# Two layers of graph attention on one core: when a group's input is loaded and transposed

## What was changed

SyncE issued the four transfers of a group's input together in slot 0. Now it issues part 0 there, part 1 behind the store of slot 0, part 2 once the scores of slot 1 are computed, and part 3 at the top of slot 1, once the exponentials of slot 1 are done. VectorE transposed two quarters in slot 0 and two in slot 1, before the slot's last add_diff. Now it transposes all four in slot 1, two before that add_diff and two behind it. VectorE's split_y now stands ahead of the late splits of v and of mix_bias, and its late weight splits stand ahead of the transposes; ScalarE's late weight splits, and in plain slots its splits of x, take other places in its order.

```diff
--- before.py
+++ after.py
@@ -122,7 +122,7 @@
 
 def transposed(k, p):
 
-    return ((0, 1), (2, 3))[p] if k < LAST - 1 and p < 2 else ()
+    return (0, 1, 2, 3) if k < LAST - 1 and p == 1 else ()
 
 
 def v_tiles(k, p):
@@ -356,10 +356,10 @@
                     sp.dma_start(x_in[SQ * i:SQ * (i + 1), blocks],
                                  group[i][:, blocks]).then_inc(x_in_loaded if half else first_x_loaded, 16)
 
-            def load_x_in(layer, n):
+            def load_x_in(layer, n, parts=range(4)):
 
                 group = (hidden if layer else x).rearrange("(t b r) (i f) -> i r t b f", b=P // SQ, r=SQ, i=4)
-                for i in range(4):
+                for i in parts:
                     src = group[i][:, bass.ds(n - layer * LAYER_PAIRS, PAIRS)].rearrange("r t b f -> r (t b) f")
                     sp.dma_start(x_in[SQ * i:SQ * (i + 1)], src).then_inc(x_in_loaded, 16)
 
@@ -423,6 +423,10 @@
             def stage(k):
                 n, layer = PAIRS * k, int(k >= STAGES)
                 for p in range(PAIRS):
+                    if p == 1 and k < LAST - 1:
+
+                        sp.wait_ge(exp_done, n + 2)
+                        load_x_in(int(k + 2 >= STAGES), n + 2 * PAIRS, (3,))
 
                     if k == 0 and p >= 1 and p < 3:
 
@@ -474,7 +478,7 @@
                             sp.wait_ge(xT_ready, KT * (k + 2))
                         else:
                             sp.wait_ge(x_lo_done, x_count(k + 1, T4))
-                        load_x_in(int(k + 2 >= STAGES), n + 2 * PAIRS)
+                        load_x_in(int(k + 2 >= STAGES), n + 2 * PAIRS, (0,))
                     if not (k == 0 and p < 3) and not (k == LAST and p == 3):
                         if k == STAGES and p == 3:
 
@@ -487,6 +491,12 @@
 
                         sp.wait_ge(normed_done, n + p - 1)
                         store(int(n + p - 2 >= LAYER_PAIRS), n + p - 2, (p + 2) % 4)
+
+                    if k < LAST - 1 and p == 0:
+                        load_x_in(int(k + 2 >= STAGES), n + 2 * PAIRS, (1,))
+
+                        sp.wait_ge(scores_ready, n + 2)
+                        load_x_in(int(k + 2 >= STAGES), n + 2 * PAIRS, (2,))
 
             for k in range(2 * STAGES):
                 stage(k)
@@ -956,20 +966,20 @@
                 if seven and within:
                     save_chain(r, 2)
                     split_next(p == 3, T2, T3, T1)
+                if eight:
+                    for m in range(2):
+                        save_plain(r, m)
+                if (k, p) in LATE:
+                    split_pair(*LATE[k, p])
                 if seven:
                     save_chain(r, 3)
                     split_next(p == 3, T4)
-                if eight:
-                    for m in range(2):
-                        save_plain(r, m)
-                    split_next(p == 2, T2, T3)
-                    split_next(p == 3, T1, T4, B11, B21)
                 if pair > 0:
                     split_y(pair - 1)
                 for half in LATE_V.get((k, p), ()):
                     split_v(1, half)
-                if (k, p) in LATE:
-                    split_pair(*LATE[k, p])
+                if eight:
+                    split_next(p == 3, T1, T4, B11, B21)
                 if seven:
                     split_next(p == 3, B22)
                 for t in within:
@@ -977,6 +987,7 @@
                 if seven:
                     split_next(p == 3, B12)
                 if eight:
+                    split_next(p == 2, T2, T3)
                     split_next(p == 3, B12, B22)
                 for t in behind:
                     save_values(group + t)
@@ -1003,9 +1014,10 @@
 
             def transpose_x(group, fts):
 
-                dve.wait_ge(x_in_loaded, 64 * (group + 1))
-                dve.wait_ge(x_lo_done, x_count(group - 1))
                 for ft in fts:
+                    if ft == 0:
+                        dve.wait_ge(x_in_loaded, 64 * (group + 1))
+                        dve.wait_ge(x_lo_done, x_count(group - 1))
                     nc.vector.transpose(xT[:, ft, :].rearrange("p (b t) -> p b t", t=SQ),
                                         x_in[:, :, SQ * ft:SQ * (ft + 1)]).then_inc(xT_ready, 1)
 
@@ -1173,19 +1185,19 @@
                     add_diff(r, 1)
                 if pair >= 2:
                     normalise(pair - 2)
-                if transposed(k, p):
-                    transpose_x(k + 2, transposed(k, p))
+                if (k, p) in LATE:
+                    split_pair(*LATE[k, p])
+                transpose_x(k + 2, transposed(k, p)[0:2])
                 if seven:
                     add_diff(r, 0)
+                transpose_x(k + 2, transposed(k, p)[2:4])
+                if pair > 0:
+                    split_y(pair - 1)
                 for half in LATE_V.get((k, p), ()):
                     split_v(1, half)
                 if k == 1 and p >= 2:
                     dve.wait_ge(mixed_raw_loaded, 16)
                     mix_bias(1, (2 * p - 4, 2 * p - 3))
-                if pair > 0:
-                    split_y(pair - 1)
-                if (k, p) in LATE:
-                    split_pair(*LATE[k, p])
                 if pair + 1 < ALL_PAIRS:
                     shift_scores(pair + 1)
                 if (k, p) == MIX_SLOT:
```

## What the kernel has to compute

```python
def layer(x, Wqkv, bqkv, Wproj, bproj, adj):      # x: (128, 64, 512) f32
    b, n, e = x.shape; h, dh = 16, 32
    qkv = (x @ Wqkv + bqkv).reshape(b, n, 3, h, dh)
    q, k, v = jnp.transpose(qkv, (2, 0, 3, 1, 4))
    mask = adj + jnp.eye(n, dtype=adj.dtype) > 0
    s = jnp.einsum('bhnd,bhmd->bhnm', q, k) / sqrt(32)
    attn = softmax(jnp.where(mask[None, None], s, finfo.min), axis=-1)
    y = jnp.einsum('bhnm,bhmd->bhnd', attn, v)
    return merge_heads(y) @ Wproj + bproj
x = layernorm(x + layer(x, *L0, adj))
x = layernorm(x + layer(x, *L1, adj))
```

## Baseline

| | before |
|---|---|
| time, median of 3 (us) | 1899.74 |
| time of the profiled execution (us) | 1901.98 |
| span of its profile (us) | 1900.2 |
| TensorE busy (us, share) | 1787.6 (94%) |
| VectorE busy | 1473.5 (78%) |
| ScalarE busy | 903.5 (48%) |
| GpSimd busy | 803.8 (42%) |
| mean granted TensorE clock | 0.973 |
| queue of the data transfers, share of the 16 DMA engines | 24.0% |

### Profiler output for the unedited kernel

The page is one execution under the profiler, slowest core; times in us unless marked ns, Lnnn a source line. Parts: engine busy times, 40 slices in busy tenths (PEclk is TensorE's granted clock), DMA queues, the critical chain, the costliest instruction groups (busy, mean ns, idle before and its releaser), DMA issues.

```text
span 1900.2 us, 58460 instructions
## 1 busy us (share of the span) xinstructions
PE 1787.6 (94%) x25572; PEld 1541.5 (81%) x25572; DVE 1473.5 (78%) x1969; ACT 903.5 (48%) x1689; POOL 803.8 (42%) x772
## 2 busy tenths in 40 slices
PE   7889999999999999999898999999999999999986
PEld 5677888888888888887776788888888888888875
DVE  4778787887787878887767877887778888878775
ACT  5444544554544545554444454554455555445432
POOL 1335544355543545551226445553335554343511
PEclk9999999999999999999999999999999999999997
DMA  9132222222212222212322222221222221222110
GB/s 211 35 79 58 61 59 62 58 63 63 52 46 63 61 64 57 64 46 61 101 68 69 67 57 65 61 57 41 63 57 64 62 63 38 60 63 63 35 46 35
DMA packets 124524, 118.63 MB, mean 62 GB/s; under 512 B 8816, under 2 KB 88688, under 8 KB 124272
## 3 DMA queue, kind: packets, MB, share of 16 engines
q1 hardware_dynamic: 123632, 113.85, 24.0%
q10 hardware_dynamic: 640, 1.05, 0.3%
HBM read 81.31 MB, written 33.55 MB: 60 GB/s over the span
## 4 chain that ended last, share of the span: by engine, by line
PE 60%; DVE 12%; POOL 12%; DMA 7%; issue 6%; ACT 2%; SPq 1%; DVEq 0%; POOLq 0%; ACTq 0%
PE acc L540 18%; PE acc L688 13%; PE acc L597 12%; POOL x_lo L1265 9%; PE acc L667 4%; DMA x_in<-in_x 4%; PE acc L569 4%; PE att L642 4%; PE att L629 3%; DMA x_in<-hidden 3%; DVE row_max L1064 2%; DVE probs L1058 2%; SPq L364 1%; POOL x_res L1223 1%; DVE yT_lo L1083 1%
## 5 line engine op out<-in xcount | busy, mean ns | idle before, releaser
L540 PE MATMUL acc<-x_hi,wqk_hi 128*128 128x256 f32 x1568 | 464.9, 296 | 10.7 <-DVE x_res L1092 7.0
L1230 POOL TENSOR_TENSOR var_eps<-mean_var,epsilon 128x1 f32<-128x1 f32 x128 | 24.3, 190 | 1022.2 <-DVE mean_var L1098 1022.2
L540 PE MATMUL acc<-x_lo,wqk_hi 128*128 128x256 f32 x1568 | 442.9, 282 | 0.0
L540 PE MATMUL acc<-x_hi,wqk_lo 128*128 128x256 f32 x1568 | 440.6, 281 | 0.0
L540 PEld LDWEIGHTS acc<-x_hi,wqk_hi 128*128 128x128 f32 x1568 | 295.6, 189 | 33.9 <-issue 12.5
L540 PEld LDWEIGHTS acc<-x_lo,wqk_hi 128*128 128x128 f32 x1568 | 295.8, 189 | 9.6 <-issue 0.2
L540 PEld LDWEIGHTS acc<-x_hi,wqk_lo 128*128 128x128 f32 x1568 | 296.5, 189 | 0.0
L873 ACT ACTIVATE partial<-acc,bias_qkv 128x256 f32<-128x256 f32 x336 | 158.4, 471 | 239.1 <-PE acc L540 229.4
L1083 DVE TENSOR_TENSOR yT_lo<-acc,yT_hi 128x512 fp32r<-128x512 f32 x128 | 88.4, 691 | 225.1 <-ACT yT_hi L903 225.1
L887 ACT ACTIVATE v_rows<-acc 64x256 f32<-64x256 f32 x496 | 187.3, 378 | 144.3 <-PE acc L597 140.0
L688 PE MATMUL acc<-wvp_hi,yT_hi 128*128 128x512 f32 x512 | 215.4, 421 | 22.0 <-DVE yT_lo L1083 18.0
(11 more groups left out here) (90 smaller groups left out, 3440.4 us busy)
## 6 DMA issues: line engine op xcount, KB each, us to landing
x_res<-in_x SPq DMA_DIRECT2D x64, 256.0 KB, 3.6
hidden<-x_res SPq DMA_DIRECT2D x64, 256.0 KB, 2.0
x_in<-hidden SPq DMA_DIRECT2D x64, 256.0 KB, 4.9
x_res<-hidden SPq DMA_DIRECT2D x64, 256.0 KB, 3.4
out<-x_res SPq DMA_DIRECT2D x64, 256.0 KB, 2.0
x_in<-in_x SPq DMA_DIRECT2D x60, 256.0 KB, 5.3
w_raw<-in_L_gnn_Wqkv SPq DMA_DIRECT2D x96, 64.0 KB, 2.0
w_raw<-in_L_gnn_Wqkv SPq DMA_DIRECT2D x16, 128.0 KB, 5.5
```

The source lines that it names most:

```text
L540: last = nc.tensor.matmul(bank, w[:, e, kk, P * j:P * (j + 1)], xs[:, e, kk, :], start=(e in (A11, A12, S3) and kk == 0 and i == 0), stop= ...
```

## Timing with the edit

Change in run time: -0.4%.

| | before | after |
|---|---|---|
| median (us), 20 runs each | 1902.14 | 1894.58 |
| lowest to highest (us) | 1894.92 to 1910.03 | 1885.44 to 1901.07 |
| profiled execution, its span (us) | 1901.98, 1900.2 | 1885.44, 1883.7 |
| TensorE busy (us, share of the span) | 1787.6 (94%) | 1778.2 (94%) |
| mean granted TensorE clock | 0.973 | 0.979 |

The ratio after to before is 0.996, with a 95% interval of 0.9945 to 0.9975: the change makes the kernel 7.6 us faster. The forecast was 1856 us, 44 us under the 1900 us that it started from.

What follows compares the result with a forecast made beforehand. The prediction took TensorE, busy for 94% of the span, to bound the kernel. Its terms summed as 1900 - 14 - 28 - 2 = 1856 us, with 1828 to 1888 us as the range.

Steps and rivals of the forecast that it cites:

- the first term: In slot 0 of nearly every group, attend's wait for add_diff goes once no transposes stand there: 14 us gained of 16.5 us.
- the largest: In scores, spaced parts of the load leave gaps for the instruction fetch and shorten the stops: 28 us gained, half of 56.
- The reading behind the term: In slot 1, the two further transposes fall into the 1.69 us in which VectorE waits ahead of split_y.
- a stop with the slow clock behind it: In scores, each stop costs about 1.9 us plus 1.4 us of slow clock, 3.3 us; 17 stops cost 56 us.
- the new order of split_y and the splits: On VectorE, split_y ahead of the late splits and mix_bias shortens part of project's 18.0 us of waits: 2 us gained.
- The way named for slower: In slot 1, part 3 lands 1.5 us late and holds add_diff and attend in 28 groups: 42 us, 1926 us; slower 0.08.

## Review

### Why the prediction was wrong

The forecast was 1856 us from 1900 us, 44 us faster, as the sum of three gains: 14, 28 and 2 us. The change brought 7.6 us (1902.14 to 1894.58 us, ratio 0.996). The direction was right, the first term was right for the transposes by themselves, and the largest failed.

**The main cause of what was gained: the transposes left slot 0.** The prediction took 14 us for attend's waits on add_diff, 16.5 us in total before. With the transposes alone moved, these waits fell to 2.0 us and the kernel took 1882.51 us beside 1898.29 us, 15.8 us less (ratio 0.9921, interval 0.9898 to 0.9943). The reading behind the term was right too: the second two transposes fit into VectorE's idle time ahead of split_y, of which 0.48 us was left where it was 1.69 us. In the whole change the same waits fell to 10.3 us only, 6.2 us less, because the moved weight splits put three long ones in their place.

**The step that failed: spaced parts shorten the stops in scores.** The prediction put 28 us on it, half of an estimated 56 us, from a stop that stood 10 us behind the issue of the four parts. It took nearness in time for a cause, and the half was a guess. The parts were not in the way: they landed 4.8 us behind their issue (median), and in the last microsecond ahead of the instruction fetch at that stop no packet began. After the change the stops in scores sum to 33.1 us, where they were 31.9 us. In nine groups of layer 0 the six of them stand before the same matmuls of a run of 64, with 55, 37, 19, 1, 56 and 38 of them left, before and after; below, x55 is the stop with 55 left. With layer 0's data cut to a sixteenth they stayed, 11.25 us for six of them. With three wide matmuls put ahead of scores they came three matmuls earlier in the run and all stops in scores summed to 23.8 us. So they belong to a place in TensorE's instruction stream and to the dense run of short matmuls around it. The size of the cost was about right: the prediction took 3.3 us for a stop with the slow clock behind it, and the clock fell behind 13 of the 17.

**What a stop is: the fetch of the next instructions.** The instruction queue moved 203 packets of 16.4 KB. In the eight traces there are 146 stops in scores, and every one ended 1.19 to 1.60 us behind the end of such a packet. Their places follow from the packets as well. By an estimate from the trace of the kernel before, a packet holds the instructions of 126 matmuls (25,572 in 203 packets) and a group has 810 matmuls (7,290 in nine groups): 13 packets are then 18 matmuls more than two groups, and 6 packets 54 fewer than one. The counts fell by 18 every two groups, and rose by 55 over the one group. What sets the start of a fetch where no data are in the way stays open.

**The spaced load costs, since its part 1 stands in the way of a fetch.** Issued behind the store of slot 0, it runs at the time of the fetch. At x37, x19 and x1 the packet began within 0.04 us of the last of these data in the changed kernel, and the three stops summed to 8.02 us. In the four traces with the load as one burst, no data were in flight when the packet began, and the three summed to 5.83 to 6.73 us. With the bytes cut to a sixteenth they summed to 6.47 us. So data can lengthen a stop, by about 0.7 us each here. At these stops of the kernel before none held up the fetch, and spacing the four parts had nothing to free. All traces side by side, where six stops are those from x55 to x38, nine groups the time between these two, and the change of layer the time from that x38 to the next stop at x38, all in us:

| kernel | transposes | load | weight splits | six stops | nine groups | change of layer |
|---|---|---|---|---|---|---|
| before | slots 0, 1 | burst | behind | 9.90 | 505.9 | 238.1 |
| new orders of the splits alone | slots 0, 1 | burst | ahead | 9.94 | 508.0 | 244.6 |
| transposes alone | slot 1 | burst | behind | 7.90 | 496.5 | 236.5 |
| change, load as one burst | slot 1 | burst | ahead | 9.46 | 496.8 | 238.3 |
| the change | slot 1 | spaced | ahead | 11.46 | 501.4 | 240.8 |
| change, weight splits back | slot 1 | spaced | behind | 12.76 | 502.5 | 233.2 |

Here "behind" and "ahead" say where the late weight splits stand to the slot's last add_diff. The moved transposes gain 9 us over the nine groups, and the spaced load gives back some 5 us. In layer 1, from the stop at x38 to that at x17 near the end, it shows no cost: 749.1 and 747.6 us with the spaced load, 750.6 and 748.4 us with the burst. With the four parts issued together and all else as changed the kernel took 1890.08 us beside 1903.60 us (ratio 0.9917, interval 0.9885 to 0.995, against 0.9945 to 0.9975 for the change: the two just touch).

**The weight splits ahead of add_diff cost.** The prediction booked 2 us of gain for the new order of split_y and the splits, and saw no loss in the splits. Project's waits on split_y fell by 0.8 us, and at the start of layer 1 the splits made attend wait 3.48 and 2.83 us. With them back behind split_y the kernel took 1887.19 us beside 1903.60 us (ratio 0.992, interval 0.9892 to 0.9948), and the stretch around the change of layer took 233.2 us instead of 240.8. In the table each kernel with the splits ahead takes longer there than the like one with them behind, by 1.7 to 7.6 us. With the new orders of the splits alone the kernel took 1891.33 us beside 1898.29 us, which does not fit a pure cost; what they bring elsewhere is open.

**A wait can hide a stop.** Before, attend in one group of layer 1 waited 1.59 us for add_diff, and no stop followed in scores. After, there is no such wait, and scores stops instead:

```profile
1172.27 0.85 PE L667 MATMUL acc<-probsT,v_rows 64*32 64x64 f32 x64 [1.59 <-DVE qk L1051]
```

```profile
1167.50 0.75 PE L639 MATMUL att<-qk 32*64 32x64 f32 x45 [1.56 <-issue]
```

The first row is of the kernel before, the second of the changed one. That group gave back nearly all of its wait.

**The way named for slower did not come.** The prediction feared that part 3, issued behind the exponentials, would land late in each of 28 groups, 42 us in all. VectorE's transposes from the third group on waited 3.8 us in all for the input, 8.4 us before.

The two costs do not add up exactly: undoing either alone gives a ratio of 0.992, and undoing both gives 0.9921. With runs of one kernel spread over 10 us or more, differences of 3 us between these variants are not resolved by their times.

### What to carry to other kernels

Before a stop without a visible cause is put down to traffic, count where it stands in the run of instructions, and look at the packets of the instruction queue around it: a stop before the same instruction in every variant has its place from the stream, and what is in flight can only change its length. A transfer moved to a quiet time can land on such a fetch. Work moved off one slot should go into idle time that the rows show in another, and whatever is moved along with it should be timed by itself; here one part of the change carried all of the gain and the others took half of it back. An order that is free in the steady stretch can still hold up the critical engine in the few slots where a layer begins.

### What the runs showed of the hardware

- TensorE's scores stop for 0.2 to 3.1 us at fixed places of the stream, and each time go on 1.2 to 1.6 us behind the end of an instruction packet of 16.4 KB, which took 0.9 to 1.7 us. Attend and scores are 128 short matmuls in about 1.65 us. Three wide matmuls between them, 0.7 us of work, shortened the stops by about 1 us each. The Trainium skill, "Runtime: NRT & Kernel Launch", section "Instruction fetch mechanics", says that each sequencer fetches its stream ahead in blocks of 16 KiB while it executes, and that crossing a block is mostly hidden. The profile agrees on the blocks: 3.33 MB in 203 packets is 16.4 KB each. At the dense runs of this kernel they are not hidden, as the stops in scores sum to 33.1 us.

```profile
q8 instruction: 203, 3.33, 0.8%
```

- An instruction packet can be held up by data. Where a store and a part of the input, 0.52 MB, were in flight ahead of it, it began within 0.04 us of their end in the changed kernel, and the stop at x37 lasted 3.10 us; where the bytes were a sixteenth the same stop lasted 2.28 us.
- Short idle times of TensorE cost more than themselves where the granted clock falls behind them. In the kernel before, the mean clock of 4 us, taken from 0.6 us behind the end of a stop, was 0.50 to 0.68 behind 13 of the 15 stops of 1.63 us or more, between the levels of 1.2 and 2.4 GHz, and 1.00, full speed, behind the other two and behind both stops of 0.57 us. The length of a stop does not settle it: behind 1.99 us without a wait ahead of it the clock stayed at 1.00 in one kernel, and behind 2.00 us before the same matmul it was 0.64 in another.
